# Adding the expert rows into the output tensor instead of an accumulator that is copied at the end

## The chip, the cores and the metric

The kernel runs on one core of one Trainium2 chip. The metric is the time of one execution on the device in microseconds, as the median of the runs. The engines are named as in the profile: PE is TensorE (matmul), PEld its weight loads, DVE is VectorE, ACT is ScalarE, POOL is GpSimd, and SP is SyncE, which in this kernel only issues transfers. A q behind a name (SPq) means the engine's own instruction queue, so DMA issues and waits for semaphores.

## What is computed

A block of cross attention and a block of a mixture of experts, both with a residual. x has 4 sequences of 512 tokens by 256 numbers, the context 4 by 1024 by 256. Of the 8 experts each token takes 2.

```python
x = x + attention(layernorm(x), ctx_1024, ...)          # 16 heads of 64
h = layernorm(x)
logits = h @ Wg                                         # 8 experts
top_vals, top_idx = top_k(logits, 2)
comb = (one_hot(top_idx) weighted by softmax(top_vals)) * alpha
for e in range(8):
    hdn = layernorm(h) * ln_w[e] + ln_b[e]
    y = gelu(hdn @ fc1_w[e] + fc1_b[e]) @ fc2_w[e] + fc2_b[e]
    out = out + y * comb[:, e:e + 1]
return x + out
```

## The kernel before

The first stage, to about 760 us, is attention, sequence by sequence. Its result with the residual stays in x1 in SBUF. For each sequence SP writes x1 into the DRAM tensor acc (line 309), 512 rows by 256 numbers, 512 KB each, once the output projection of that sequence has been added. acc is internal to the program and has (16 + 1) * 128 = 2176 rows: 2048 of tokens, and 128 spare ones. The spare ones are written once from a block of zeros by ScalarE's queue (line 536). In the same stage GpSimd scatters the normalised rows of each token to the regions of its two experts in another DRAM tensor, rows_by_expert (line 404).

The second stage is the experts, from about 800 us on. It works through TILES = 39 tiles of 128 rows of rows_by_expert. Rows that only fill a tile up carry the number of a spare row, so that what is added for them lands in acc's last 128 rows. For every tile:

- SP loads the tile's rows into a ring of 6 (X_RING, line 1178). Ahead of load t it waits until the add of tile t - 6 has landed.
- TensorE transposes the rows (line 1360), multiplies by the first weights for tile t + 1 (lines 1369 to 1371) in turns with the second for tile t (1378, 1380).
- ScalarE scales the rows (1222) and applies the gelu (1232).
- VectorE splits the gelu's result into two float16 parts (1313, 1315), and makes the tile's result y_out in a ring of 3 (Y_RING, lines 1322, 1325, 1328). Line 1322 waits for TensorE's last matmul of the tile (hid_used), and for the add of three tiles earlier (row_added).
- GpSimd adds the 128 rows of y_out, each 1 KB, into the rows of acc that the tile's tokens name, with one indirect DMA that accumulates (line 1209). It waits for y_done ahead of each, and behind each for row_added, so that one add has landed before the next is issued. A token has two experts, so two adds go to its row.

The stage's order is written out by hand; nothing is reordered by a scheduler. At its end SP waits for all 39 adds, copies the 2048 token rows of acc into out, 2 MB from DRAM to DRAM in one DMA (lines 1193 and 1194), and waits for this copy (stored). GpSimd ends behind the landing of its last add. All engines then meet at the end of the block (line 1432).

Of the kernel before, what the change touches and what calls it, by code (L numbers as in the profile page):

```python
# [14 lines left out]
F32 = mybir.dt.float32  # L15
# [7 lines left out]
P = 128  # L23
B = 4
N = 512
S = 1024
D = 256
# [16 lines left out]
TT = B * NT  # L44
# [1069 lines left out]
    return (on_sync, on_gpsimd, on_scalar, on_vector, on_tensor), shared  # L1114


def experts_part(nc, A, T, W, sem, sb, shared, out):

    rows, acc, ident, vec_t, ps = T["rows"], T["acc"], T["ident"], T["vec_t"], T["ps"]
    filled, region, xf = T["filled"], T["region"], T["xf"]  # L1120
# [11 lines left out]
    def scratch(at, shape):  # L1132
# [23 lines left out]
    x_turned, x_hi_done, x_lo_done, picked = sem("x_turned"), sem("x_hi_done"), sem("x_lo_done"), sem("picked")  # L1156
    h_ready, gelu_done, hid_hi_done, hid_done, hid_used = (
        sem("h_ready"), sem("gelu_done"), sem("hid_hi_done"), sem("hid_done"), sem("hid_used"))
    y_half_done, y_sum_done, y_done, row_added, stored = (
        sem("y_half_done"), sem("y_sum_done"), sem("y_done"), sem("row_added"), sem("stored"))  # L1160

    LATE = {0: [(5, 0), (5, 1)], 1: [(5, 2), (5, 3)], 2: [(6, 0), (6, 1)], 3: [(6, 2), (6, 3)], 4: [(7, 0), (7, 1)], 5: [(7, 2), (7, 3)]}
    BEFORE = [(e, i) for e in range(3, 5) for i in range(PIECES)]
# [1 line left out]
    def on_sync(sp):  # L1165
        sp.wait_ge(acc_set, B * 16)
        sp.dma_start(b2_all, A["L0_ffn_fc2_b"].rearrange("e d -> (e d)").partition_broadcast(P)).then_inc(b2_in, 16)

        def weights(e, freed):
            for i in range(PIECES):  # L1170
                sp.wait_ge(W.lo_done, freed * PIECES + i + 1)
                W.load(sp, e, i)

        def load(t):
            if t >= X_RING:
                sp.wait_ge(row_added, (t - X_RING + 1) * 16)
            at = sp.value_load(rows_at[0:1, t:t + 1], min_val=0, max_val=E * REGION + (SPARE - 1) * P)
            sp.dma_start(x_in[:, t % X_RING], rows[bass.ds(at, P), :]).then_inc(row_loaded[t % X_RING], 16)

        weights(5, 1)  # L1180
        sp.wait_ge(owners_done, 3)
        sp.wait_ge(shared["spare_cleared"], 16)
        sp.wait_ge(sorted_rows, 2 * TT * 16)
        for t in range(3):
            load(t)
        weights(6, 4)
        for t in range(3, X_RING):
            load(t)
        weights(7, 5)
        for t in range(X_RING, TILES):  # L1190
            load(t)
        sp.wait_ge(row_added, TILES * 16)
        sp.dma_start(out.rearrange("b n d -> (b n) d").rearrange("(p r) d -> p (r d)", p=P),
                     acc[0:TT * P, :].rearrange("(p r) d -> p (r d)", p=P)).then_inc(stored, 16)
        sp.wait_ge(stored, 16)

    def constants_on_gpsimd(pool):
        pool.iota(tile_no[:], [[1, TILES]], base=0, channel_multiplier=0, allow_small_or_imprecise_dtypes=True).then_inc(tile_const, 1)
# [152 lines left out]
    def on_tensor(pe):  # L1351
# [56 lines left out]
        for t in range(TILES):  # L1408
# [16 lines left out]
            if t + 3 < TILES:  # L1425
                load_at(t + 3)

    return (on_sync, on_gpsimd, on_scalar, on_vector, on_tensor), constants_on_gpsimd


def program(nc, A, out):
    with ExitStack() as ctx:
        def sb(name, shape, dt):
            return ctx.enter_context(nc.sbuf_tensor(name, shape, dt))

        def sem(name):
            return ctx.enter_context(nc.semaphore(name))

        T = {
            "space": sb("space", [P, 16384], F32),  # L1440
            "w2": sb("w2", [P, E * KF * D], F32),
            "xf": sb("xf", [P, TT, ROW_W], F32),
            "w_even": sb("w_even", [P, PIECES, 1024], F32),
            "w_odd": sb("w_odd", [P, PIECES, 1024], F32),
            "spare": sb("spare", [P, 1056], F32),
            "filled": sb("filled", [P, E], F32),
            "region": sb("region", [P, E], F32),
            "x1": sb("x1", [P, TT, D], F32),
            "ident": sb("ident", [P, P], F32),
            "vec_t": sb("vec_t", [P, P], F32),  # L1450
            "ps": ctx.enter_context(nc.psum_tensor("ps", [P, 8, 512], F32)),
        }
        T["rows"] = nc.dram_tensor("rows_by_expert", (E * REGION + SPARE * P, ROW_W), F32, kind="Internal").ap()
        T["acc"] = nc.dram_tensor("acc", ((TT + 1) * P, D), F32, kind="Internal").ap()
        W = Weights(A, T, sem)
        attention, shared = attention_part(nc, A, T, W, sem, sb)
        experts, constants_on_gpsimd = experts_part(nc, A, T, W, sem, sb, shared, out)
        block = ctx.enter_context(nc.Block())

        @block.sync  # L1460
        def _(sp):
            attention[0](sp)
            experts[0](sp)

        @block.gpsimd
        def _(pool):
            constants_on_gpsimd(pool)
            attention[1](pool)
            experts[1](pool)

        @block.scalar
        def _(act):
            attention[2](act)
            experts[2](act)

        @block.vector
        def _(dve):
            attention[3](dve)
            experts[3](dve)

        @block.tensor
        def _(pe):
            attention[4](pe)
            experts[4](pe)
# [22 lines left out]
```

## Time and profile before

| | us |
|---|---|
| median of 3 runs | 1053.04 |
| lowest and highest | 1052.84, 1053.23 |
| the profiled execution | 1056.3 |
| its span, first to last instruction | 1054.2 |
| busy in the span: PE, DVE, ACT, POOL | 928.2, 902.8, 804.9, 173.0 |

All times in the trace are from the start of the span of the one profiled execution. That execution took 2.1 us more than its span, and 3.3 us more than the median. "To landing" is the time from a DMA's issue to its semaphore. A row "A <- B" of a wait names who waited and what released it.

### The profile page before, as it was taken

The page shows a single profiled execution, that of the slowest core. Times are in us where ns is not written, and L with a number is a line of the kernel's source. Part 1 is how long each engine was busy: PE and PEld are TensorE (multiplying, and loading weights), DVE is VectorE, ACT ScalarE, POOL GpSimd, SP SyncE. Part 2 cuts the span into 40 slices and gives each one's busy share as a digit, 9 for nine tenths or more (in the row PEclk, how much of TensorE's full clock was granted, in tenths as well). Part 3 has the DMA queues.
Part 4 walks back from the last instruction along what each step waited for, and adds up shares of the span by engine and source line. Part 5 has one row for each costly group of instructions (what it writes and reads, how often), then busy time and mean ns, then how long its engine had stood idle before and what let it go on. Part 6 is the DMA issues. An engine that isn't in the chain of part 4 may idle for free.

```text
span 1054.2 us, 32610 instructions
## 1 busy us (share of the span) xinstructions
PE 928.2 (88%) x13103; PEld 657.2 (62%) x13103; DVE 902.8 (86%) x1622; ACT 804.9 (76%) x1276; POOL 173.0 (16%) x167
## 2 busy tenths in 40 slices
PE   1788999999899999989999999999525999999993
PEld 1365666767566766656776666766424777777772
DVE  5799999999999999999999999999866966666662
ACT  2688998889788898888889889888536866666661
POOL 4020000012200004220000410000241232323231
PEclk9999999999999999999999999999756999999997
DMA  7800000080000027000003700002574422222224
GB/s 263 230 2 2 2 2 2 18 211 22 2 2 2 2 79 191 22 1 2 2 3 114 176 22 2 3 2 81 182 265 155 94 46 45 49 46 49 48 38 100
DMA packets 52432, 67.99 MB, mean 64 GB/s; under 512 B 3336, under 2 KB 48256, under 8 KB 52128
## 3 DMA queue, kind: packets, MB, share of 16 engines
q1 hardware_dynamic: 44608, 56.12, 18.1%
q0 software_dynamic: 7232, 9.60, 5.6%
q8 instruction: 110, 1.80, 0.7%
q14 instruction: 34, 0.28, 0.1%
q10 hardware_dynamic: 448, 0.19, 0.1%
HBM read 35.90 MB, written 32.10 MB: 64 GB/s over the span
## 4 chain that ended last, share of the span: by engine, by line
DVE 44%; PE 37%; ACT 8%; issue 5%; POOL 2%; DMA 2%; ACTq 0%; SPq 0%; DVEq 0%; POOLq 0%
DVE space L637 18%; DVE space L632 8%; DVE w L572 6%; PE ps L1378 6%; PE ps L965 4%; ACT space L484 4%; PE ps L1369 3%; PE ps L1371 3%; PE ps L1370 3%; PE ps L923 3%; PE ps L1380 3%; PE ps L1023 2%; PE ps L929 2%; POOL rows_by_expert L404 2%; DVE space L645 2%
## 5 line engine op out<-in xcount | busy, mean ns | idle before, releaser
L637 DVE SCALAR_TENSOR_TENSOR space<-space 128x1024 f16<-128x1024 f16 x256 | 315.2, 1233 | 12.9 <-ACT space L484 12.4
L484 ACT ACTIVATE space<-space 128x1024 f16<-128x1024 f32 x256 | 267.7, 1055 | 71.3 <-DVE space L632 70.5
L477 ACT ACTIVATE space<-ps 128x1024 f32<-128x1024 f32 x256 | 247.6, 1022 | 17.9 <-PE ps L965 17.6
L982 PE MATMUL ps<-w,space 128*128 128x65 f16 x2048 | 201.7, 195 | 6.0 <-DVE space L637 6.0
L984 PE MATMUL ps<-w,space 128*128 128x64 f16 x2048 | 201.7, 193 | 0.0
L986 PE MATMUL ps<-spare,space 128*128 128x65 f16 x2048 | 201.3, 194 | 0.0
L982 PEld LDWEIGHTS ps<-w,space 128*128 128x128 f16 x2048 | 187.8, 98 | 12.8 <-DVE space L637 7.4
L965 PE MATMUL ps<-w 64*128 64x512 f16 x1536 | 190.6, 382 | 0.5 <-ACT space L477 0.5
L984 PEld LDWEIGHTS ps<-w,space 128*128 128x128 f16 x2048 | 187.3, 99 | 4.6
L986 PEld LDWEIGHTS ps<-spare,space 128*128 128x128 f16 x2048 | 187.4, 98 | 0.0
L632 DVE TENSOR_SCALAR space<-space 128x1024 f32<-128x1024 f32 x256 | 166.1, 687 | 5.1 <-ACT space L477 4.4
L1232 ACT ACTIVATE spare<-ps,now 128x128 f32<-128x128 f32 x312 | 89.2, 372 | 80.0 <-PE ps L1371 79.3
L1369 PE MATMUL ps<-xf,space 128*128 128x128 f16 x624 | 125.0, 222 | 2.7 <-DVE x L1315 1.7
L1370 PE MATMUL ps<-xf,space 128*128 128x128 f16 x624 | 124.8, 220 | 0.0
L1371 PE MATMUL ps<-xf,space 128*128 128x128 f16 x624 | 124.5, 220 | 0.0
L1378 PE MATMUL ps<-w,x 128*128 x312 | 117.5, 378 | 1.4 <-DVE x L1315 1.4
L572 DVE SCALAR_TENSOR_TENSOR w<-ps,w 128x512 f16<-128x512 f32 x160 | 109.3, 683 | 3.2 <-ACT w L465 1.9
L965 PEld LDWEIGHTS ps<-w 64*128 64x128 f16 x1536 | 64.8, 95 | 70.0 <-issue 2.8
L404 POOL DMA_INDIRECT rows_by_expert<-xf,place_u x32 | 41.2, 1287 | 392.1 <-DVE place_u L754 383.6
L1209 POOL DMA_INDIRECT acc<-xf x39 | 67.7, 1735 | 179.3 <-DVE xf L1328 164.0
L1369 PEld LDWEIGHTS ps<-xf,space 128*128 x624 | 60.6, 97 | 39.3 <-issue 5.5
L1380 PE MATMUL ps<-w,x 128*128 x312 | 84.9, 272 | 0.0
(179 smaller groups left out, 1472.4 us busy)
## 6 DMA issues: line engine op xcount, KB each, us to landing
rows_by_expert<-blank SPq DMA_DIRECT2D x32, 530.0 KB, 12.2
w_even<-in_L_ffn_fc_w SPq DMA_DIRECT2D x12, 512.0 KB, 4.4
w_odd<-in_L_ffn_fc_w SPq DMA_DIRECT2D x12, 512.0 KB, 5.3
xf<-rows_by_expert SPq DMA_DIRECT2D x39, 132.5 KB
w_even<-in_ctx SPq DMA_DIRECT2D x4, 1024.0 KB, 6.3
space<-in_L_ffn_fc_w SPq DMA_DIRECT2D x8, 512.0 KB, 10.1
w_even<-in_x SPq DMA_DIRECT2D x4, 512.0 KB, 7.1
space<-in_L_xattn_Wkv SPq DMA_DIRECT2D x2, 1024.0 KB, 13.1
```

Of the source, the lines that this page charges most:

```text
L477: act.activation(expo[:, u % E_RING], ps[:, bank:bank + 2, :].rearrange("p a b -> p (a b)"), ACT.Exp, scale=DH ** -0.5, bias=math.log(LO_S ...
L484: act.activation(p_hi[:, u % P_RING], expo[:, u % E_RING], ACT.Copy, scale=1 / LO_SCALE).then_inc(hi_done, 1)
L572: return dve.scalar_tensor_tensor(out=out, in0=full, scalar=scale, in1=hi, op0=ALU.mult, op1=ALU.subtract)
L632: dve.tensor_scalar(e, e, LO_SCALE * math.exp(CLIP), LO_SCALE * math.exp(-CLIP), ALU.min, ALU.max).then_inc(clip_done, 1)
L637: dve.scalar_tensor_tensor(out=p_lo[:, u % P_RING], in0=p_hi[:, u % P_RING], scalar=-LO_SCALE, in1=expo[:, u % E_RING], op0=ALU.mult, op1= ...
L965: ins = pe.matmul(ps[:, S_BANK + 2 * (u % 2) + h, :], k[rows, parity, t], qrys[rows, parity, part], start=i == 0, stop=i == len(terms) - 1)
L982: pe.matmul(o_ps(h, n, OW), p_hi[:, slot, w], vals[:, parity, st, h, 0:OW], start=st == 0 and n == 0, stop=False, skip_group_check=True)
L984: pe.matmul(o_ps(h, n, DH), p_hi[:, slot, w], vals_lo[:, parity, st, h], start=False, stop=False, skip_group_check=True)
L986: ins = pe.matmul(o_ps(h, n, OW), p_lo[:, slot, w], vals_s[:, parity, st, h, 0:OW], start=False, stop=st == ST - 1, skip_group_check=True)
L1369: pe.matmul(h, w_hi, xt_hi[:, parity, k], start=f == 0 and k == 0, stop=False, skip_group_check=True)
L1370: pe.matmul(h, w_hi, xt_lo[:, parity, k], start=False, stop=False, skip_group_check=True)
L1378: pe.matmul(ps[:, Y_BANK + parity], hid_hi[:, parity, half, c], w, start=half == 0 and f == 0, stop=False, skip_group_check=True)
```

## The change

The tensor acc is gone. The name T["acc"] now stands for out itself, which gets 2176 rows in place of 2048, and the kernel's function returns the first 2048. SP's copy from acc to out, its semaphore and its wait are removed; SP's wait for the 39 adds stays and is now its last. The writes of x1, of the spare rows and of the adds are the same instructions with another target.

```diff
@@ -1190,9 +1189,6 @@
         for t in range(X_RING, TILES):
             load(t)
         sp.wait_ge(row_added, TILES * 16)
-        sp.dma_start(out.rearrange("b n d -> (b n) d").rearrange("(p r) d -> p (r d)", p=P),
-                     acc[0:TT * P, :].rearrange("(p r) d -> p (r d)", p=P)).then_inc(stored, 16)
-        sp.wait_ge(stored, 16)
...
@@ -1451,10 +1447,10 @@
...
-        T["acc"] = nc.dram_tensor("acc", ((TT + 1) * P, D), F32, kind="Internal").ap()
+        T["acc"] = out
...
@@ -1500,7 +1496,7 @@
...
-    out = nc.dram_tensor("out", (B, N, D), F32, kind="ExternalOutput").ap()
+    out = nc.dram_tensor("out", ((TT + 1) * P, D), F32, kind="ExternalOutput").ap()
     program(nc, aps, out)
     r = run_bass_kernel_spmd(nc, [arrays], core_ids=[0])
-    return r.results[0]["out"]
+    return r.results[0]["out"][0:TT * P].reshape(B, N, D)
```

The rest of the diff is the argument out of experts_part, and the semaphore stored.

SP's queue before, from the last load of rows to the end of the program (rows_at is the table of where a tile's rows begin):

```order
L1177 TENSOR_LOAD rows_at [waits row_added]
L1177 ISA x2
L1178 ISA
L1178 DMA xf<-rows_by_expert 128x265
L1193 DMA out<-acc 32x16384 [waits row_added]
L1432 UNCONDITIONAL_BRANCH [waits stored]
```

SP's queue now, at the same place (the lines have moved up by one to four):

```order
L1176 TENSOR_LOAD rows_at [waits row_added]
L1176 ISA x2
L1177 ISA
L1177 DMA xf<-rows_by_expert 128x265
L1428 UNCONDITIONAL_BRANCH [waits row_added]
```

The copy is out, and the wait that stood ahead of it stands ahead of the end.

GpSimd's queue before, the last scatter to rows_by_expert and all 39 adds:

```order
L404 DMA rows_by_expert<-xf,place_u 17280x265 x7
L1209 DMA acc<-xf 2176x256 [waits y_done,acc_cleared,acc_set]
L1209 DMA acc<-xf 2176x256 [waits y_done,row_added] x38
L1432 UNCONDITIONAL_BRANCH [waits row_added]
```

GpSimd's queue now:

```order
L1205 DMA out<-xf 2176x256 [waits y_done,acc_cleared,acc_set]
L1205 DMA out<-xf 2176x256 [waits y_done,row_added] x38
L1428 UNCONDITIONAL_BRANCH [waits row_added]
```

Nothing moved here; the target has another name.

## Rows read from the trace of the kernel before

**Rows 1.** The page, part 1: busy time, share of the span, instructions.

```profile
span 1054.2 us, 32610 instructions
PE 928.2 (88%) x13103; PEld 657.2 (62%) x13103; DVE 902.8 (86%) x1622; ACT 804.9 (76%) x1276; POOL 173.0 (16%) x167
```

**Rows 2.** The view by stretches, core 0: stretch, length, busy per engine, clock, DMA.

```profile
core 0: us, PE busy (x) PEld busy (x) DVE busy (x) ACT busy (x) POOL busy (x), PEclk, DMA share, GB/s
...
815.00:850.00 35.00, 33.56 (x367) 24.91 (x368) 32.72 (x63) 29.76 (x80) 9.82 (x6) 1.00 0.42 99
850.00:900.00 50.00, 49.77 (x563) 37.99 (x560) 31.27 (x75) 30.76 (x102) 14.62 (x9) 1.00 0.30 48
900.00:950.00 50.00, 49.82 (x563) 38.23 (x563) 32.67 (x79) 31.62 (x104) 14.61 (x9) 1.00 0.29 48
950.00:1000.00 50.00, 49.78 (x563) 38.05 (x561) 31.35 (x74) 30.73 (x102) 14.74 (x9) 1.00 0.30 48
...
1045.40:1054.20 8.80, 0.00 (x0) 0.00 (x0) 0.00 (x0) 0.00 (x0) 0.00 (x0) 0.50 0.67 238
```

**Rows 3.** Waits of SP's own queue from 1010 us: in total, times, longest.

```profile
SPq L1193 <- DMA acc<-xf: 31.9, 1, 31.9
SPq L1432 <- DMA out<-acc: 7.8, 1, 7.8
...
SPq L1432 <- PEq L1432: 0.2, 1, 0.2
```

**Rows 4.** The timeline of POOL: start, length, idle time before it and its releaser.

```profile
817.69 1.73 POOL L1209 DMA_INDIRECT acc<-xf  x1 [21.50 <-DVE xf L1328]
...
848.90 1.75 POOL L1209 DMA_INDIRECT acc<-xf  x1 [4.41 <-DVE xf L1328]
...
1002.22 1.75 POOL L1209 DMA_INDIRECT acc<-xf  x1 [4.12 <-DVE xf L1328]
...
1031.71 1.86 POOL L1209 DMA_INDIRECT acc<-xf  x1 [4.16 <-DVE xf L1328]
1037.40 1.75 POOL L1209 DMA_INDIRECT acc<-xf  x1 [3.83 <-DVE xf L1328]
1041.65 1.55 POOL L1209 DMA_INDIRECT acc<-xf  x1 [2.50 <-DMA acc<-xf]
```

**Rows 5.** The timeline of SP from 1030 us on: start, length of the issue.

```profile
1045.43 0.61 SPq L1193 DMA_DIRECT2D out<-acc  x1
```

**Rows 6.** The DMA view, issues: KB each where known, median us to landing.

```profile
acc<-blank ACTq DMA_DIRECT2D x1, 128.0 KB, 6.2
...
out<-acc SPq DMA_DIRECT2D x1, 8.4
```

**Rows 7.** The chain that ended last, its end in order of time.

```profile
1036.30 0.37 DVE xf L1328
...
1037.40 3.99 DMA acc<-xf
1041.39 0.27 issue
1041.65 1.55 POOL acc L1209
```

**Rows 8.** The view of line 1209, the adds: waits for it, landing.

```profile
who waited for it (us, times):
  DVE xf L1322: 22.9, 30
...
DMA to landing us min/median/max: 3.7/4.0/5.7
```

**Rows 9.** The same view, the six adds from 815 to 850 us.

```profile
DMA to landing us min/median/max: 3.8/3.9/4.7
```

**Rows 10.** The timeline of PE and DVE from 1017 us.

```profile
1017.40 0.27 PE L1380 MATMUL ps<-w,x 128*128 x1
...
1017.82 0.42 DVE L1322 SCALAR_TENSOR_TENSOR xf<-ps,x 128x256 f32<-128x256 f32 x1 [0.76 <-DMA acc<-xf]
```

More of the change, by code:

```diff
@@ L1114, in attention_part, with experts_part @@
     return (on_sync, on_gpsimd, on_scalar, on_vector, on_tensor), shared
-def experts_part(nc, A, T, W, sem, sb, shared, out):
+def experts_part(nc, A, T, W, sem, sb, shared):
     rows, acc, ident, vec_t, ps = T["rows"], T["acc"], T["ident"], T["vec_t"], T["ps"]
@@ L1158, in experts_part @@
         sem("h_ready"), sem("gelu_done"), sem("hid_hi_done"), sem("hid_done"), sem("hid_used"))
-    y_half_done, y_sum_done, y_done, row_added, stored = (
-        sem("y_half_done"), sem("y_sum_done"), sem("y_done"), sem("row_added"), sem("stored"))
+    y_half_done, y_sum_done, y_done, row_added = sem("y_half_done"), sem("y_sum_done"), sem("y_done"), sem("row_added")
     LATE = {0: [(5, 0), (5, 1)], 1: [(5, 2), (5, 3)], 2: [(6, 0), (6, 1)], 3: [(6, 2), (6, 3)], 4: [(7, 0), (7, 1)], 5: [(7, 2), (7, 3)]}
@@ L1453, in program @@
         T["rows"] = nc.dram_tensor("rows_by_expert", (E * REGION + SPARE * P, ROW_W), F32, kind="Internal").ap()
-        T["acc"] = nc.dram_tensor("acc", ((TT + 1) * P, D), F32, kind="Internal").ap()
+        T["acc"] = out
         W = Weights(A, T, sem)
         attention, shared = attention_part(nc, A, T, W, sem, sb)
-        experts, constants_on_gpsimd = experts_part(nc, A, T, W, sem, sb, shared, out)
+        experts, constants_on_gpsimd = experts_part(nc, A, T, W, sem, sb, shared)
         block = ctx.enter_context(nc.Block())
```

## Prediction

> **What bounds the kernel now.** I read the view from the outside in, because the change touches one queue at the very end. The page says that TensorE is busy for 88% of the span and VectorE for 86% [rows 1]. Split by stretches, TensorE is busy 49.8 of every 50 us in the expert stage between 850 and 1000 us, and from 1045.40 us to the end at 1054.20 us no engine executes anything: four compute engines at zero, 8.80 us [rows 2]. So the expert stage is bound by TensorE, and the tail by something that is no engine. The part of the queue's own waits names it: SP waits 31.9 us for the last of the adds into acc, then issues the copy, and waits 7.8 us for that copy at the end of the program (line 1432) [rows 3]. That is the whole of the tail, and it is serial: the copy reads acc, so it cannot start before the last add has landed, and the program cannot end before the copy has landed.
>
> The tail in numbers. The last add starts on GpSimd at 1041.65 us [rows 4], and the copy is issued at 1045.43 us, for 0.61 us [rows 5]. The end of the copy's issue is 1045.43 + 0.61 = 1046.04, and 7.8 us later, at 1053.84, SP is released. The copy's own row gives the same from the other side: 8.4 us from issue to landing [rows 6], 1045.43 + 8.4 = 1053.83. The span ends at 1054.2, so 1054.2 - 1053.84 = 0.36 us of closing work stands behind the landing; a wait of 0.2 us of the queue for TensorE's queue is in it [rows 3].
>
> **The change part by part.**
>
> The copy goes away (line 1193), with its semaphore and its wait. Both lay alone on the path: no engine was busy beside them [rows 2], so nothing hid any part of the 8.4 us, and the whole of it is a gain. What is late next is the last add. SP already waits for its landing before it issues the copy; in the changed kernel the same wait stands directly ahead of the end, and GpSimd waits for the same semaphore there both before and after. SP could issue at 1045.43, so the last add had landed by then. I put the 0.36 us of closing work behind that: the new end is 1045.43 + 0.36 = 1045.79, against 1054.2. Saved: 8.41 us. Bounds of this term: not over 1054.20 - 1045.43 = 8.77, all that follows the copy's issue, if the closing work fell away as well. As the low end I take 7.8 - 0.36 - 0.3 = 7.1 us: the wait at line 1432 alone [rows 3], with the closing work paid a second time, and 0.3 us for GpSimd, which is late by 0.27 us when it is released by a landing (the chain shows 0.27 us of issue between the landing at 1041.39 and its start at 1041.65 [rows 7]). I take 8.41, since the landing is a direct reading.
>
> A rule bears on the size of this term, and nothing else hangs on this paragraph. The trace shows 8.4 us for the 2 MB copy from DRAM to DRAM [rows 6]. The Trainium skill, page "DMA: Bandwidth & Descriptors", section "Anatomy of one DMA — SWDGE (gpsimd) path", fits a transfer as about 2.0 us plus its bytes at 436 GB/s. By that fit, an estimate from the page, the copy would be 2.0 + 2.10 MB / 436 GB/s = 6.8 us and the forecast 1.6 us higher, at 1046.2. The row decides, as it is this very transfer.
>
> The target of the other writes moves from acc to out. Nothing is added or moved on any engine. GpSimd's 39 adds, SP's four writes of x1 and ScalarE's write of the spare rows keep their places, shapes, sizes and waits; only the tensor they address is another. The two orders of the end show it: SP loses one row, and GpSimd's rows only change a name. The rows of 1 KB and their stride are the same too. The trace has no small write into out, so what an add costs there has to be bounded. The nearest rows are the adds into acc, which is DRAM as well: 3.7 to 5.7 us from issue to landing, 4.0 at the median [rows 8]; beside heavy traffic, 99 GB/s between 815 and 850 us [rows 2], their median is 3.9 and the longest 4.7 [rows 9]. I take no change, as every one of these writes is DRAM to the same 16 engines and the size is equal.
>
> Where a change of landing would show. The chain at the end shows that the last add is held by the landing of the one before it: 3.99 us of landing, 0.27 of issue, then the last add at 1041.65 [rows 7], which lands by 1045.43, 3.8 us later. These two stand in a row on the path, so a landing longer by d costs 2d there. Ahead of them it costs nothing at first. The adds start at 848.90 and 31 tiles later at 1031.71 [rows 4], 182.81 / 31 = 5.90 us apart, which is TensorE's pace. An add with its landing and re-issue takes 4.0 + 0.27 = 4.27 us of these, so 1.6 us of slack hide a longer landing. The page says the opposite at one place: VectorE at line 1322 waited 22.9 us in 30 pieces for the adds into acc [rows 8]. That is a wait for two semaphores put down to the one that came last by the profile. With the ring of three outputs it needs the add of three tiles earlier, and at 1017.82 us [rows 10] that one, started at 1002.22 [rows 4], had landed some 11 us before. What it needed was TensorE's last matmul of the tile, line 1380, which began at 1017.40 for 0.27 us [rows 10]. So that group is TensorE's wait and no term for this change.
>
> The bounds of the two last adds: with both at the shortest landing, 3.7, they gain 0.3 + 0.1 = 0.4 us; with both at the longest in the trace, 5.7, they lose 1.7 + 1.9 = 3.6 us. I take 0, the value of the median.
>
> The sum. On the profiled execution: 1054.2 - 8.41 = 1045.8 us of span. That execution took 1056.3 us, 2.1 us around its span, and the median of the runs is 1053.04, 3.3 us below it. No row tells how the 3.3 us spread over the stages, so I take the saving as it stands from the median, and leave a shorter copy to the third rival: 1053.04 - 8.41 = 1044.63.
>
> **The rivals.**
>
> First, slower: adds into out land late. The place is the loop on GpSimd, which lets one add land before it issues the next. Once landing plus 0.27 us is more than TensorE's 5.90 us, from a landing of 5.63 us on, GpSimd sets the pace of all tiles. The start of the first add is 817.69 [rows 4]; with 38 steps behind it and one landing L, the adds end at 817.69 + 38 (L + 0.27) + L. This meets the old landing of the copy, 1053.84, at 39 L = 225.9, L = 5.79 us. So from 5.8 us on, against 4.0 now, the change loses. The nearest row for a dearer write is the write of the spare rows, 128 KB as an add is, at 6.2 us [rows 6]: it would give 817.69 + 38 * 6.47 + 6.2 = 1069.75, 15.9 us above 1053.84, or 1069.0 us on the median's scale. For it: only that no trace shows how out answers. Against it: that row is from the stage of the loads, and of 39 adds only single ones reach 5.6 or 5.7 us. I give it 3 in 100.
>
> Second, no change: what ends the program is no DMA but something as long that the copy hid, an end of a queue or of an engine that also takes until 1054 us. The time would stay 1053.0. Against it: all four compute engines are idle from 1045.4 on [rows 2], and the queue's own waits leave only 0.2 us to anything but the copy [rows 3]. The change does take the copy out of SP's order, so the form in which it doesn't do what it says is this one. I give it 2 in 100.
>
> Third, a smaller gain: the landing into out is longer by about 1 us, less than the slack. Then the two last adds cost 2 us more and the time is 1053.04 - 8.41 + 2 = 1046.6. A copy that is shorter in an execution without the profiler than in the profiled one gives a time in the same place: with the lower bound 7.1 of the term it is 1045.9. I give these together 13 in 100.
>
> **How the numbers follow.** The forecast, the copy's landing taken off and all else as it was, has the other 82 in 100 and a time of 1044.6. Its own low end is 1053.04 - 8.77 - 0.4 = 1043.9, from the upper bound of the term and the shortest landings; another 0.7 is for shifts of the tiles ahead. So 1043.2. The high end is meant to take in the third rival, 1046.6, but not the longest landings of both last adds, 1048.2; I put it at 1046.9. A measurement of this kernel can tell a difference of about 0.2%, 2.1 us. Faster by more than that: the forecast and the smaller gains, 0.95. Within it: 0.02. Slower: 0.03.
>
> **What would show it.** In the profile of the changed kernel the tail behind the last add should be under 0.5 us, with no row of SP after its last load of rows, and SP's last wait at the end of the program should be for the adds, some 32 us long. GpSimd's adds should keep 4.0 us to landing and starts 5.9 us apart, and the last should start near 1041.7 and land near 1045.4. HBM traffic should fall by the 2.1 MB that were read and the 2.1 MB that were written. The prediction is wrong in its main step if the span ends more than 1 us after the last landing, wrong in the term of the target if the median landing of the adds moves by more than 0.3 us, and wrong in the price of the copy if both hold and the time still falls by less than 7.5 us.

## The result, and the profile after

The changed kernel takes 1051.75 us (median of 12 runs, 1050.31 to 1053.63), the kernel before 1053.29 us in the same job (1052.84 to 1056.15). The ratio is 0.9974, with a 95% interval from 0.9964 to 0.9984. That is 2.7 us faster, between 1.7 and 3.8, where 8.4 us and a time of 1044.6 us had been forecast. Each of the two kernels moves by about 3 us from run to run, and their medians alone lie 1.5 us apart, so differences are read from the ratios with their intervals and from the ends of the traces.

The page of the changed kernel has the same load on every engine [rows 1], and less traffic:

```profile
span 1050.7 us, 32609 instructions
...
PE 926.1 (88%) x13103; PEld 655.8 (62%) x13103; DVE 902.7 (86%) x1622; ACT 804.8 (77%) x1276; POOL 172.5 (16%) x167
...
HBM read 33.80 MB, written 30.00 MB: 61 GB/s over the span
```

Against 35.90 MB read and 32.10 MB written before, the copy's 2.1 MB are gone on both sides. The tail in the view by stretches, as [rows 2] (the last column is the GB/s that the DMA moved):

```profile
1044.30:1050.70 6.40, 0.00 (x0) 0.00 (x0) 0.00 (x0) 0.00 (x0) 0.00 (x0) 0.50 0.00 0
```

So there is still a tail of 6.4 us in which no engine is busy, and now no byte moves in it either. The view of the adds, as [rows 8], and the timeline of GpSimd, as [rows 4]:

```profile
L1205 POOL DMA_INDIRECT out<-xf x39: 1552/1726/1960, 816.4 to 1040.6; - x39
...
DMA to landing us min/median/max: 3.7/4.0/5.8
```

```profile
847.79 1.72 POOL L1205 DMA_INDIRECT out<-xf  x1 [4.52 <-DVE xf L1324]
...
1030.68 1.89 POOL L1205 DMA_INDIRECT out<-xf  x1 [4.18 <-DVE xf L1324]
1036.37 1.73 POOL L1205 DMA_INDIRECT out<-xf  x1 [3.81 <-DVE xf L1324]
1040.56 1.55 POOL L1205 DMA_INDIRECT out<-xf  x1 [2.46 <-DMA out<-xf]
```

The adds land as before, 4.0 us at the median, and start (1030.68 - 847.79) / 31 = 5.90 us apart as before. What is missing of the gain shows in the waits of SP's own queue, as [rows 3]:

```profile
SPq L1428 <- DMA out<-xf: 31.7, 1, 31.7
SPq L1428 <- PEq L1428: 6.2, 1, 6.2
```

SP is released by the last landing, and then waits 6.2 us at the end of the block, where it waited 0.2 us before. The name behind the arrow says TensorE's queue, but that is only the last link of the meeting of all engines. Who came late is seen in the view of the closing line, which lists the instructions that the queues run there: number, duration in ns, first and last start.

```profile
L1428 POOLq EVENT_SEMAPHORE  x2: 17/17/17, 1050.5 to 1050.6; - x2
L1428 ACTq DRAIN  x1: 1167/1167/1167, 1033.8 to 1033.8; - x1
L1428 PEldq DRAIN  x1: 1148/1148/1148, 1037.2 to 1037.2; - x1
L1428 DVEq DRAIN  x1: 368/368/368, 1039.5 to 1039.5; - x1
...
L1428 POOLq COMPARE_BRANCH  x1: 41/41/41, 1044.3 to 1044.3; - x1
L1428 POOLq DRAIN  x1: 6030/6030/6030, 1044.5 to 1044.5; - x1
L1428 SPq DRAIN  x1: 7/7/7, 1044.5 to 1044.5; - x1
```

Every engine's queue ends with a drain, an instruction that stands nowhere in the kernel's text: the end of the block adds it. That of GpSimd takes 6.03 us. It starts 0.2 us behind the landing and ends at 1050.5; GpSimd reports at 1050.5, and the span is over at 1050.7. The same view of the kernel before, in the trace that the prediction was made from, has the very same drain:

```profile
L1432 POOLq EVENT_SEMAPHORE  x2: 17/17/17, 1054.0 to 1054.1; - x2
...
L1432 POOLq DRAIN  x1: 6030/6030/6030, 1045.6 to 1045.6; - x1
L1432 SPq COMPARE_BRANCH  x1: 38/38/38, 1053.8 to 1053.8; - x1
```

There it ran from 1045.6 to 1051.6, beside the copy, ended 2.2 us ahead of the copy's landing, and was hidden by it. The tail behind the last landing was 1054.2 - 1045.43 = 8.77 us, and is 1050.7 - 1044.3 = 6.4 us. The difference of 2.4 us agrees with the ratio. The other 1.1 us between the two spans lie ahead of the tail: the first add starts at 816.42 us instead of 817.69. Twelve executions of the changed kernel have spans from 1048.3 to 1051.6, so 1.1 us between two single executions need no cause in the change.

### The profile page after: what moved, and what is told of

Its sections match the earlier page's. It is cut to its first block, busy times and chain, and to the rows that moved or that the text cites. A ratio compares the mean times of both kernels' runs of the same rounds, so it can differ in the third digit from the quotient of the medians.

```text
span 1050.7 us, 32609 instructions
## 1 busy us (share of the span) xinstructions
PE 926.1 (88%) x13103; PEld 655.8 (62%) x13103; DVE 902.7 (86%) x1622; ACT 804.8 (77%) x1276; POOL 172.5 (16%) x167
## 4 chain that ended last, share of the span: by engine, by line
DVE 44%; PE 37%; ACT 8%; issue 5%; POOL 2%; DMA 2%; ACTq 0%; SPq 0%; DVEq 0%; POOLq 0%
DVE space L637 18%; DVE space L632 8%; DVE w L572 6%; PE ps L1374 6%; ACT space L484 4%; PE ps L965 4%; PE ps L1365 4%; PE ps L1367 3%; PE ps L1366 3%; PE ps L923 3%; PE ps L1376 3%; PE ps L1023 2%; PE ps L929 2%; POOL rows_by_expert L404 2%; DVE space L645 2%
## 5 line engine op out<-in xcount | busy, mean ns | idle before, releaser
L1205 POOL DMA_INDIRECT out<-xf x39 | 67.3, 1726 | 179.8 <-DVE xf L1324 164.3
```

## The experiments

The theory that they test: two pieces of closing work ran side by side, the copy and the drain of GpSimd. The rivals are that something else takes 6 us at the end of any program (B), and that the drain's work has to be done anyway and would move to another wait (C).

**Without the drain, after.** The drain of GpSimd at the block's end can be left out where all its DMAs have been waited for, by one engine or another, as they have here.

```diff
-        block = ctx.enter_context(nc.Block())
+        block = ctx.enter_context(nc.Block(no_gpsimd_drain=True))
```

> The changed kernel, with GpSimd's drain at the end of the block left out (every DMA has been waited for by then). Theory A, the 6.03 us drain of GpSimd ends the changed kernel: its landing at 1044.3 us is then followed by some 0.4 us, the time falls by 6.0 us against the changed kernel, to 1045.7 us (ratio to the kernel before 0.993). Rival B, the closing 6 us are some other work at the end of every program that the drain only shows: the time stays 1051.7. Rival C, the drain does work that moves to another wait: between the two.

1047.21 us against 1055.33 us of the kernel before in this job, ratio 0.9922 (0.9906 to 0.9939): 8.2 us faster. SP's queue at the end:

```profile
SPq L1428 <- DMA out<-xf: 31.6, 1, 31.6
...
SPq L1428 <- PEq L1428: 0.2, 1, 0.2
```

The span ends at 1045.8, 0.5 us behind the landing at 1045.3. This is the gain that had been forecast, within the interval. The drain's work did not move to another wait, so rivals B and C fall. The option also changes how the queues meet: in the view of the closing line each of them then runs two EVENT_SEMAPHORE, where all but GpSimd's ran one. That the gain is not from this is shown by the last experiment, which keeps the block's end as it was.

**Without the drain, before.** The same edit to the kernel before.

> The kernel before, with GpSimd's drain at the end left out and the copy kept. Theory A: the drain there ended at 1051.6 us, under a copy that landed at 1053.84, so nothing is gained: 1053.3 us, ratio 1.000. Rival B says the same. A rival D, that the drain runs against the copy and makes it longer, gives a gain of up to 1.5 us.

1054.87 us, ratio 0.9998 (0.9989 to 1.0007). SP still waits 7.8 us for the copy, which lands 8.4 us after its issue as before. The drain cost nothing there, and did not slow the copy (the expectation's rival D).

**A small copy, before.** The kernel before, with a copy of 128 rows in place of 2048; it leaves out the other 1920 rows of the output.

```diff
-        sp.dma_start(out.rearrange("b n d -> (b n) d").rearrange("(p r) d -> p (r d)", p=P),
-                     acc[0:TT * P, :].rearrange("(p r) d -> p (r d)", p=P)).then_inc(stored, 16)
+        sp.dma_start(out.rearrange("b n d -> (b n) d")[0:P, :], acc[0:P, :]).then_inc(stored, 16)
```

> The kernel before with the copy cut to the first 128 of 2048 rows (the rest of the output is not written). It keeps SP's copy and its wait, but the copy lands in about 3 to 4 us. Theory: GpSimd's drain of 6.03 us, which starts 0.2 us behind the same landing, then ends the program, and the time is that of the changed kernel, ratio 0.997, with the drain's end some 2.4 us earlier than the end in the kernel before. Rival, that the copy's bytes do not matter and the change gained its time elsewhere: the ratio stays 1.000; or, that nothing but the copy stands at the end: the time falls by over 4 us, ratio 0.996 or less.

1052.50 us, ratio 0.9976 (0.9966 to 0.9987), the same as the changed kernel beside it, 0.9979 (below). The copy lands in 2.4 us, sooner than the 3 to 4 us expected, and SP then waits at the end for others:

```profile
SPq L1431 <- PEq L1431: 3.8, 1, 3.8
SPq L1431 <- DMA out<-acc: 1.8, 1, 1.8
```

```profile
L1431 POOLq DRAIN  x1: 6030/6030/6030, 1043.6 to 1043.6; - x1
```

It does not matter whether the copy is gone or only short. Either way the drain ends the program. This kernel still adds into acc and has the same gain, so none of it comes from the move of the writes to out. From 2.4 us for 0.131 MB and 8.4 us for 2.097 MB the copy's bytes cost 6.0 us per 1.97 MB, an estimate of 328 GB/s; the two copies also go in different pieces (32 packets against 48).

**The changed kernel again**, on the chip of the small copy.

> The changed kernel once more, on the same chip as the other three, so that they can be compared with it. Theory: ratio 0.997, a tail of 6.4 us behind the last landing, with a drain of 6.03 us in it.

1052.88 us against 1055.03, ratio 0.9979 (0.9970 to 0.9987); drain 6.03 us, SP's wait 6.2 us. The result repeats.

**The last wait gone.** GpSimd doesn't wait for the landing of its last add; SP does.

```diff
-            pool.wait_ge(row_added, (t + 1) * 16)
+            if t + 1 < TILES:
+                pool.wait_ge(row_added, (t + 1) * 16)
```

> The changed kernel, in which GpSimd does not wait for the landing of its last add (SP still does), so its drain can begin at the end of the last issue, some 2.2 us earlier. If the drain is a fixed 6.03 us of work from its start on, it ends 2.2 us earlier and the time is 1049.5. If it ends a fixed time after the last DMA's issue or landing, the drain is longer in the trace (8.2 us) and the time stays 1051.7.

1050.30 us, ratio 0.9952 (0.9936 to 0.9968), about 2.3 to 2.8 us below the two measurements of the changed kernel.

```profile
L1429 POOLq DRAIN  x1: 7823/7823/7823, 1039.6 to 1039.6; - x1
L1429 SPq COMPARE_BRANCH  x1: 38/38/38, 1043.6 to 1043.6; - x1
```

The queue takes the drain up while the last add is still being issued (from 1039.83 for 1.55 us, to 1041.38), and it ends at 1047.42, 6.04 us behind that issue. So 1.8 of its 7.8 us stand beside the issue, and the other 6.0 us ran on through the landing at 1043.6. The drain is work of GpSimd from its last issue on, and its length does not depend on when that DMA lands: the first of the two cases that were laid out.

**Two early drains.** They ask what the length of a drain is made of.

```diff
         pool.wait_ge(acc_cleared, 16)
+        pool.drain()
+        pool.drain()
         for t in range(TILES):
```

> The changed kernel with two further drains of GpSimd in a row ahead of its first add, where it is idle for 21 us. They tell what the length of a drain depends on. If it is a fixed price once DMAs have been issued: both take some 6.0 us, as the last does, and the time stays 1051.7. If it is paid per DMA since the drain before: the first takes some 6 us or less, the second under 0.2 us, and the last, with 39 DMAs behind it in place of 73, is shorter than 6.03 us; were it in proportion, 3.2 us, and the time 1049.

1050.35 us, ratio 0.9950 (0.9934 to 0.9966), 2.5 to 3.1 us below the two measurements of the changed kernel. The two early drains and the last:

```profile
L1203 POOLq DRAIN  x1: 16346/16346/16346, 783.3 to 783.3; - x1
```

```profile
L1204 POOLq DRAIN  x1: 47/47/47, 799.6 to 799.6; - x1
```

```profile
L1430 POOLq DRAIN  x1: 3232/3232/3232, 1045.7 to 1045.7; - x1
```

The first was taken up while the scatters were still being issued. Their last issue starts at 794.66 and takes 1.97 us, to 796.63, and the drain ends at 799.60, 3.0 us later, with 34 DMAs behind it (32 scatters and the loads of bo and Wg). The second, with none, takes 0.05 us. The last, with 39, takes 3.23 us in place of 6.03 us for 73. The step is (6.03 - 3.23) / 34 = 0.082 us per DMA, and 39 of them make 3.2 us. So the drain is paid per DMA, or per something that grows with them, that GpSimd has issued since the drain before.

**Sixteen tiny DMAs.** They tell DMAs from the rows that they move.

```diff
         pool.wait_ge(acc_cleared, 16)
+        for i in range(16):
+            pool.dma_start(tiny[0:1, 8 * i:8 * i + 8], A["L0_ffn_Wg"][i:i + 1, :]).then_inc(tiny_in, 16)
         for t in range(TILES):
...
+        pool.wait_ge(tiny_in, 16 * 16)
```

> The changed kernel with 16 further DMAs issued by GpSimd in its idle stretch ahead of the first add, each of one row of 32 bytes. They tell whether the final drain is paid per DMA or per row moved. Per DMA: 6.03 + 16 * 0.082 = 7.3 us, and the time is 1.3 us above the changed kernel, 0.9986 of the kernel before. Per row or byte (the other 73 DMAs move 128 rows nearly all): it stays at 6.0 us and the ratio at 0.9974.

```profile
L1432 POOLq DRAIN  x1: 7339/7339/7339, 1042.9 to 1042.9; - x1
```

(7.339 - 6.030) / 16 = 0.082 us again, for DMAs of a single row of 32 bytes. It is paid per DMA, not per row or byte. Nor is it paid per packet: the sixteen brought 512 packets to the queue of GpSimd's DMAs (software_dynamic), 32 each, where the two last adds have 288, 144 each. That queue in the changed kernel, and here:

```profile
q0 software_dynamic: 7232, 9.60, 5.7%
```

```profile
q0 software_dynamic: 7744, 9.60, 5.8%
```

The time was 1054.60 us, ratio 0.9995 (0.9986 to 1.0005), 1.7 us above the changed kernel beside it where 1.3 us had been expected; the difference of the two is inside the intervals. If that difference is real, sixteen DMAs of 32 bytes, issued 240 us earlier in an idle stretch, took back most of the gain; what the trace shows for certain is the drain that is 1.3 us longer, with SP's wait for it at 7.5 us in place of 6.2.

**A drain behind each add.** If the price can be paid where GpSimd idles, the drain at the end should be short.

```diff
             pool.wait_ge(row_added, (t + 1) * 16)
+            pool.drain()
```

> The changed kernel with a drain of GpSimd behind the landing of every add, where it otherwise idles 4.1 us per tile. The theory is now: the drain at the end costs about 0.08 us for each of GpSimd's DMAs since the drain before it (3.23 us for 39, 6.03 us for 73), and starts when the last issue ends. Then the final drain is about 0.1 us, the drains between lie in idle time but for the one between the last two adds, and the time is that of the changed kernel without the drain, 0.992 of the kernel before. Rival: each drain has a price of its own of over 1 us, or delays the next add: the adds move apart by more than 5.9 us and the time is 1052 or more.

```profile
L1208 POOLq DRAIN  x39: 113/113/2928, 821.4 to 1044.3; - x39
```

```profile
L1429 POOLq DRAIN  x1: 46/46/46, 1044.4 to 1044.4; - x1
```

1047.28 us, ratio 0.9924 (0.9911 to 0.9937): 8.0 us faster than the kernel before, equal to the version without the closing drain (0.9922). The first drain takes 2.93 us for 35 DMAs, the others 0.11 us, and the closing one 0.05 us; the adds still start 5.9 us apart. The block's end is that of the changed kernel, with its drains and its meeting, so the 6 us were GpSimd's drain and nothing else there. Both versions are faster than the two kernels of this study.

This kernel also settles the reading of VectorE's wait at line 1322 [rows 8]. Here the adds land 0.2 us sooner after their issue, 3.8 us at the median, and most of the waits are put down to TensorE. Before (the line that goes with the 22.9 us of [rows 8]), and here (who waited, who released, us, times, longest):

```profile
DVE xf L1322 <- PE ps L1380: 3.6, 3, 1.7
```

```profile
DVE xf L1319 <- PE ps L1377: 24.1, 30, 1.7
...
DVE xf L1319 <- DMA out<-xf: 2.3, 3, 0.8
```

The names changed, but the 33 waits are 26.5 us in all before and 26.4 us here. Had VectorE waited for the landings, they would have become shorter. It was TensorE's wait all along, as argued.

## Why the prediction was wrong, point by point

**The copy's length: right, that it lay alone: wrong.** It took 8.4 us, and without the drain its removal does give 8.2 us. But the prediction had it that "both lay alone on the path" and that "nothing hid any part of the 8.4 us". GpSimd's drain ran beside the copy for 6.0 of them, so only what stood out beyond it was to be had.

**What is late next: wrong, and this is the step that failed.** The prediction said that "what is late next is the last add" and put "the 0.36 us of closing work behind that". The 0.36 us had been measured behind the copy's landing, 2.2 us after GpSimd had finished its drain. Moved 8.4 us ahead they do not hold: GpSimd passes the same landing and then drains for 6.03 us. The tail of 6.4 us behind the last landing is also the prediction's own sign that its main step is wrong (more than 1 us). With the drain in the sum, the end is 1045.6 + 6.03 = 1051.6, and 0.2 us for the meeting as measured after (1050.5 to 1050.7), so 1051.8 in place of 1045.8, a gain of 2.4 us. The trace of the changed kernel and the ratio have both about that.

**How it was missed.** Two views were taken for a proof that nothing else was there. That "no engine executes anything" [rows 2] is what the view says, but a drain is an instruction of the queue and is not counted as busy: the stretch from 1044.30 us on, above, has GpSimd at 0.00 while its drain runs. "The queue's own waits leave only 0.2 us to anything but the copy" [rows 3] is true of SP's queue, and says who came last, not what had come just before. The view that answers is that of the closing line, for all queues, and it was at hand: it has GpSimd's drain of 6030 ns.

**The second rival, no change:** its mechanism was the true one, "an end of a queue or of an engine" that the copy hid, but it was thought of as all or nothing, as long as the copy, and given 2 in 100. Being 2.2 us shorter, it left a gain between the rivals. The term came out at 2.4 us. Its bounds, 7.1 to 8.77 us, were made from the rows of the copy and of the last adds, with nothing for what ran beside the copy, and so did not hold it.

**The target of the writes: right.** The adds into the output land in 4.0 us at the median, 3.7 to 5.8, against 4.0 and 3.7 to 5.7. Of the 39 adds a single one reached the first rival's 5.8 us, and the adds kept the distance of 5.90 us. That VectorE's wait at line 1322 is no term of the change was right too.

**The fit, and the length of a drain.** The Trainium skill's page "DMA: Bandwidth & Descriptors", section "Anatomy of one DMA — SWDGE (gpsimd) path", gives its fit for DMAs that GpSimd issues, and the copy was issued by SP. The estimate of 6.8 us from it was 1.6 us below the 8.4 us of the trace, in both kernels that kept the whole copy; the error of the forecast lay elsewhere. Of drains, the Trainium skill's page "VectorE: DVE Perf Modes", section "The DRAIN you can't avoid", says that those around a kernel are constant and take about 12 ns on all five engines. The trace comes near it for SP (7 ns), and differs for the closing ones of the others: 0.37 us on VectorE, 1.15 us on TensorE, 1.17 us on ScalarE, 6.03 us on GpSimd. By the page's figure, as an estimate, this kernel would have come out at the forecast; the measurement decides.

## What to carry to other kernels

Before you book the removal of the last thing in a program as a gain, look at what every queue does at the closing line, and take the second latest as the new end. A view that names the releaser gives the one that came last and hides the one 2 us ahead of it. If GpSimd issues DMAs, its drain at the end grows with their number. Here it could be left out, as all of them had been waited for, or be paid in drains where GpSimd idles. What else a program may need the closing drain for, no run here shows; the drains in idle time leave it in place and gain as much.

## What the runs showed of the hardware that had not been expected

- GpSimd's drain costs 0.082 us for each DMA that it issued since its last drain, the same for indirect DMAs of 128 rows and for loads of a single row of 32 bytes: 0.05 us for none, 0.11 for one, 2.93 for 35, 3.23 for 39, 6.03 for 73, 7.34 for 89.
- The drain runs beside the landing of the last DMA: begun at the end of the issue, it ended 6.0 us behind it, though that DMA landed in between.
- Behind a drain the issue of an indirect add takes 1.55 us at the median instead of 1.73 us (39 adds each). A drain is not the only thing that goes with 1.55 us: the last add takes it in the kernel before too [rows 4]. The cause stays open.
